# An attention layer with its output projection in rounded high and low parts, the next turn's first scores ahead of it, and a warm-up of TensorE

**Trace summary.** How to read it: one execution, slowest core, us unless ns; L and a number is a source line. 1 busy time by engine, 2 the same in 40 slices (tenths; PEclk the granted TensorE clock), 3 DMA queues, 4 the chain that set the end, 5 groups by cost and what they waited for, 6 DMA issues and landing times.

```text
span 836.8 us, 16398 instructions
## 1 busy us (share of the span) xinstructions
PE 776.7 (93%) x5968; PEld 702.9 (84%) x5968; DVE 527.8 (63%) x1404; ACT 476.3 (57%) x1292; POOL 263.3 (31%) x479
## 2 busy tenths in 40 slices
PE   0779999999999999999789999999989999999998
PEld 0679989898989989898668888878888888888987
DVE  5964454446464554755689887764688676675665
ACT  2635363544435453544189789997446656655654
POOL 7322020201011020202257455556293070070160
PEclk9989999999999999999999999999999999999999
DMA  8813333331414233435310020000220000000000
GB/s 227 228 27 77 86 77 76 86 77 53 94 35 104 48 77 76 86 76 160 93 39 2 2 59 11 20 2 2 67 85 1 20 0 20 20 1 1 20 1 20
DMA packets 37504, 47.22 MB, mean 56 GB/s; under 512 B 4720, under 2 KB 32624, under 8 KB 37424
## 3 DMA queue, kind: packets, MB, share of 16 engines
q1 hardware_dynamic: 35040, 42.42, 20.7%
q0 software_dynamic: 944, 2.16, 1.0%
q10 hardware_dynamic: 1440, 1.59, 0.9%
HBM read 30.43 MB, written 15.73 MB: 55 GB/s over the span
## 4 chain that ended last, share of the span: by engine, by line
PE 39%; ACT 4%; DVE 4%; POOL 2%; issue 1%; DMA 1%; SPq 0%; DVEq 0%; ACTq 0%
PE mix_ring L1392 12%; PE mix_scores L1407 8%; PE mix_scores L1408 4%; PE mix_ring L1334 2%; ACT mix_probs L1442 2%; PE mix_ring L1279 2%; PE mix_ring L1346 2%; PE mix_scores L1268 1%; PE mix_ring L1240 1%; PE mix_ring L1305 1%; POOL mix_probs L1174 1%; PE mix_ring L1296 1%; PE mix_ring L1347 1%; DMA stage<-in_w 1%; PE mix_ring L1311 1%
## 5 line engine op out<-in xcount | busy, mean ns | idle before, releaser
L496 POOL TENSOR_SCALAR attn_probs<-attn_probs,attn_inverse 128x128 f32<-128x128 f32 x128 | 48.6, 380 | 299.3 <-DVE attn_inverse L810 291.6
L1615 DVE TENSOR_TENSOR mix_hid_lo<-mix_gelu,mix_hid_hi 128x512 fp32r<-128x512 f32 x96 | 80.3, 838 | 67.2 <-ACT mix_hid_hi L1495 66.4
L1407 PE MATMUL mix_scores<-mix_w,mix_hid_hi 128*128 128x384 f32 x384 | 115.9, 359 | 0.2
L1491 ACT ACTIVATE mix_gelu<-mix_ring,mix_b 128x512 f32<-128x512 f32 x96 | 65.7, 685 | 86.0 <-PE mix_ring L1392 79.9
L1408 PE MATMUL mix_scores<-mix_w,mix_hid_lo 128*128 128x192 f32 x384 | 96.5, 251 | 0.0
L1174 POOL TENSOR_SCALAR mix_probs<-mix_probs,mix_inverse 128x128 f32<-128x128 f32 x192 | 72.2, 399 | 57.0 <-DVE mix_inverse L1573 57.0
L669 ACT ACTIVATE attn_probs<-ps_scores,attn_neg_max 128x128 f32<-128x128 f32 x128 | 45.4, 366 | 73.5 <-DVE attn_neg_max L806 73.5
L1407 PEld LDWEIGHTS mix_scores<-mix_w,mix_hid_hi 128*128 128x128 f32 x384 | 72.2, 188 | 5.3 <-DVE mix_hid_lo L1615 0.8
L1408 PEld LDWEIGHTS mix_scores<-mix_w,mix_hid_lo 128*128 128x128 f32 x384 | 73.1, 190 | 3.3
L1442 ACT ACTIVATE mix_probs<-mix_scores,mix_neg_max 128x128 f32<-128x128 f32 x192 | 67.9, 395 | 1.9 <-DVE mix_neg_max L1565 1.8
L1208 POOL TENSOR_SCALAR bias_part<-mix_b,mix_gates 128x192 f32<-128x192 f32 x64 | 38.3, 616 | 93.9 <-DVE mix_gates L1651 92.7
(11 more groups left out here) (301 smaller groups left out, 2348.9 us busy)
## 6 DMA issues: line engine op xcount, KB each, us to landing
v_rows<-attn_v_flat SPq DMA_DIRECT2D x16, 768.0 KB, 3.8
attn_v_rows<-v_rows SPq DMA_DIRECT2D x128, 96.0 KB, 3.8
stage<-in_w SPq DMA_DIRECT2D x5, 576.0 KB, 6.0
stage<-in_w SPq DMA_DIRECT2D x10, 192.0 KB, 3.3
stage<-in_w SPq DMA_DIRECT2D x5, 384.0 KB, 4.4
attn_stage_main<-in_w_qkv SPq DMA_DIRECT2D x2, 768.0 KB, 11.5
h_rows<-hin SPq DMA_DIRECT2D x8, 192.0 KB, 2.0
mix_h<-h_rows SPq DMA_DIRECT2D x4, 384.0 KB, 3.3
```

The lines of the kernel that those rows point to most:

```text
L496: last = nc.gpsimd.tensor_scalar(probs[:, n, j, :], probs[:, n, j, :], inverse[:, n, j:j + 1], float(D) ** -0.5, ALU.mult, ALU.mult)
L1407: nc.tensor.matmul(ps_out[:, b, 0:2 * D], hid_hi[:, i % 3, tile], w2[:, c, :, :], start=c == 0, stop=False)
L1491: nc.scalar.activation(gelu[:, i % 2, :], ring[:, bank("L1", i), :], ACT.Gelu, bias=b1[:, f * HC + c:f * HC + c + 1]).then_inc(chunk_read, 1)
L1615: nc.vector.tensor_tensor(hid_lo[:, i % 3, :], gelu[:, i % 2, :], raw(hid_hi[:, i % 3, :]), ALU.subtract).then_inc(lo_ready, 1)
```

**Timings so far.**

- time, median of 3 runs: 840.09 us
- the profiled execution's own time: 838.52 us
- its span: 836.8 us
- TensorE matmul busy: 776.7 us (93%)
- VectorE busy: 527.8 us (63%)
- ScalarE busy: 476.3 us (57%)
- GpSimd busy: 263.3 us (31%)
- first matmul: at 21.57 us
- TensorE waits for the normalised rows (`X`), 8 times: 31.1 us, the longest 21.6

**Computes.**

```python
h = token_embedding_with_layernorm(x, mask)              # 16 x 128 tokens of width 192
# attention on layernorm(h)
qkv = x @ W_qkv + b_qkv                                  # 192 -> 3 * 1536
q, k, v = (a.reshape(b, 8, n, 192) for a in split(qkv))  # a plain reshape: 8 groups of consecutive tokens
energy = jnp.einsum('bhqd,bhkd->bhqk', q, k)
attn = softmax(energy) / sqrt(192)
out = jnp.einsum('bhal,bhlv->bhav', attn, v).reshape(b, n, 8 * 192)
h = h + out @ W_proj + b_proj                            # 1536 -> 192
h = h + ffn(layernorm(h))                                # 12-head attention, dense layer, 4 experts
```

**Patch.**

- The projection's weights are split by GpSimd into `hi` (rounded to fp32r) and `lo` (the rest) and stand side by side. For each of 12 blocks of rows TensorE multiplies the high part of the mixed rows by both (384 columns) and the low part by `hi` (192 columns), in fp32r, instead of one fp32 matmul of 192 columns. The high parts of the mixed rows are written by ScalarE (`R`, and now `E` too), the low parts by VectorE (`R` new, `E` instead of its copy); `F` adds two halves of the result to the residual, one after the other.
- The weights are loaded after the last split of the q, k, v weights, on GpSimd's queue, and GpSimd splits them (2304 columns, two operations) ahead of the mixer's weights and of the first `I`.
- The first scores of the next turn (`U0`) stand in front of O4; for the first turn they are at the end of `WAY_IN`. `X0` moves behind `T0` and `S2`. `G2` moves from behind O6 to behind `G1`.
- Before its first transposes TensorE does 17 more of the identity, from the second step of the first norm on. ScalarE's high parts of the k weights come after `X0`.
- In `dense_rows` of the next layer the main transposes of both tiles come first, then the tail ones.

```diff
-        WAY_IN = (... " N0 N1 N2 N3 N4 N5 L0 X0 W0 L1 L2 V0 L3 V1 L4 V2 L5 Q0 Q1 L6 Q2 Q3 L7 Q4 Q5 L8 "
-                  + " ".join(f"A{EMBED_PARTS + i} Q{6 + 2 * i} Q{7 + 2 * i}" for i in range(EMBED_PARTS)))
-        TURN = """S0 +N0 +N1 S1 +N2 I0 -Z15 V3 +N3 +N4 +N5 V4 I1 V5 +X0 T0 S2 S3 T1 I2 M0 R0 +Q0 ...
-                  +B0 +Q6 +Q7 +B1 ... -G0 O0 *Z6 O1 M2 R2 -Z17 *Z7 O2 O3 F0 -H2 -G1 -Z18 *Z8 *Z9 +Q12 ...
-                  +B5 +Q17 *Z10 M3 E1 R3 -Z19 *Z11 +Q18 +B6 +Q19 +Q20 +B7 +Q21 +Q22 +B8 +Q23 *Z12 O4 *Z13 O5 *Z14 O6 -G2 O7 F1"""
+        WAY_IN = (... " N0 N1 N2 N3 N4 N5 L0 X0 W0 W1 L1 L2 V0 L3 V1 L4 V2 L5 Q0 Q1 L6 Q2 Q3 L7 Q4 Q5 L8 "
+                  + " ".join(f"A{EMBED_PARTS + i} Q{6 + 2 * i} Q{7 + 2 * i}" for i in range(EMBED_PARTS)) + " S0")
+        TURN = """+N0 +N1 S1 +N2 I0 -Z15 V3 +N3 +N4 +N5 V4 I1 V5 T0 S2 +X0 S3 T1 I2 M0 R0 +Q0 ...
+                  +B0 +Q6 +Q7 +B1 ... -G0 O0 *Z6 O1 M2 R2 -Z17 *Z7 O2 O3 F0 -H2 -G1 -G2 -Z18 *Z8 *Z9 +Q12 ...
+                  +B5 +Q17 *Z10 M3 E1 R3 -Z19 *Z11 +Q18 +B6 +Q19 +Q20 +B7 +Q21 +Q22 +B8 +Q23 *Z12 +U0 O4 *Z13 O5 *Z14 O6 O7 F1"""
...
+            if "S" in do:
+                do["U"] = lambda turn, *place: do["S"](turn + 1, *place)
...
-            pool.wait_ge(weights_lo[W_Q], VCUTS)
+            for w in (W_V, W_K, W_Q):
+                pool.wait_ge(weights_lo[w], VCUTS)
+            pool.dma_start(proj_raw[:, 0:CHUNKS, :], dram["w_proj_main"]...).then_inc(proj_raw_loaded, 16)
+            pool.dma_start(proj_raw[:, CHUNKS:KTILES, :], dram["w_proj_tail"]...).then_inc(proj_raw_loaded, 16)
+            pool.wait_ge(proj_raw_loaded, 32)
+            nc.gpsimd.tensor_scalar(w_out[:, :, 0, :], proj_raw[:, :, :], 1.0, 1.0, ALU.mult, ALU.mult).then_inc(proj_hi, 1)
+            pool.wait_ge(proj_hi, 1)
+            nc.gpsimd.tensor_tensor(w_out[:, :, 1, :], proj_raw[:, :, :], raw(w_out[:, :, 0, :]), ALU.subtract).then_inc(proj_lo, 1)
+            pool.wait_ge(proj_lo, 1)
...
+            def warm_up():
+                pe.wait_ge(ident_ready, 2)
+                pe.wait_ge(dve_step.sem, WARM_FROM)
+                for _ in range(WARM_TURNS):
+                    nc.tensor.transpose(ring[:, RING - 1, 0:P], keep["ident"][:, :], keep["ident"][:, :])
...
-                    w = w_out_main[:, c] if c < CHUNKS else w_out_pairs[:, c - CHUNKS]
-                    last = nc.tensor.matmul(out_of(b), mixed_rows[:, c, :], w, start=c == 0, stop=c == KTILES - 1)
+                    nc.tensor.matmul(out_of(b), mixed_hi[:, c, :], w_out[:, c, :, :], start=c == 0, stop=False)
+                    last = nc.tensor.matmul(out_of(b)[:, 0:D], mixed_lo[:, c, :], w_out[:, c, 0, :], start=False, stop=c == KTILES - 1)
...
+            def mains_low(turn, n, slot, hi, source):
+                dve.wait_ge(mains_hi.sem, mains_hi.at(turn, n))
+                if (turn, n) == (0, 0):
+                    dve.wait_ge(proj_lo, 1)
+                nc.vector.tensor_tensor(mains_of(n, mixed_lo), from_mixed(), raw(mains_of(n, mixed_hi)), ALU.subtract).then_inc(mains_taken.sem, 1)
...
-                nc.vector.tensor_tensor(h[:, t, :], out_of(b), h[:, t, :], ALU.add).then_inc(out_read.sem, 1)
+                nc.vector.tensor_tensor(h[:, t, :], out_of(b)[:, 0:D], h[:, t, :], ALU.add).then_inc(half_added.sem, 1)
+                dve.wait_ge(half_added.sem, half_added.at(turn, b))
+                nc.vector.tensor_tensor(h[:, t, :], out_of(b)[:, D:2 * D], h[:, t, :], ALU.add).then_inc(out_read.sem, 1)
```

More of the change, by code:

```diff
@@ L252, in attention @@
         w_q, w_k, w_v = keep["w_qkv"]
-        w_out_main, w_out_pairs = keep["w_proj"]
+        w_out = keep["w_proj"]
         b_qk = sb("b_qk", [P, 2 * QKV // P])
@@ L273, in attention @@
         v_rows = sb("v_rows", [P, UNIT, GROUPS, D])
-        mixed_rows = sb("mixed_rows", [P, KTILES, P])
+        mixed_hi = sb("mixed_hi", [P, KTILES, P], F32R)
         v_raw = v_rows[:, :, :, :].rearrange("p b g d -> p (b g d)")
         stage_base = aligned(nc.sbuf_base)
-        stage = [(sb(f"stage_main{i}", [P, QKV])[:, :], sb(f"stage_tail{i}", [TAIL, QKV])[:, :]) for i in range(2)]
+        sb("stage_space", [P, 2 * 3 * D + 3 * D])
+        mixed_lo = nc.alloc_sbuf_tensor_at("mixed_lo", [P, KTILES, P], F32R, offset=aligned(nc.sbuf_base))
+        sb("mixed_lo_space", [P, KTILES * P + 8])
+        assert 4 * KTILES * D <= nc.sbuf_base - stage_base
+        proj_raw = nc.alloc_sbuf_tensor_at("proj_raw", [P, KTILES, D], F32, offset=stage_base)
+        staged = lambda name, rows, at: nc.alloc_sbuf_tensor_at(name, [rows, QKV], F32, offset=at)[:, :]
+        stage = [(staged("stage_main0", P, keep["w_proj_base"]), staged("stage_tail0", TAIL, keep["w_proj_base"] + 4 * QKV)),
+                 (staged("stage_main1", P, keep["w_proj_base"] + 8 * QKV), staged("stage_tail1", TAIL, stage_base))]
         stage.append((v_raw[:, 0:QKV], v_raw[0:TAIL, QKV:2 * QKV]))
@@ L290, in attention @@
         ps_pairs = ps("ps_pairs", [P, 512])
+        WARM_FROM, WARM_TURNS = 2, 17
         QK_SLOTS = 2 * QKV // P
@@ L300, in attention @@
         HIS_OF = {"X": 2}
-        WAY_IN = (" ".join(f"A{i}" for i in range(EMBED_PARTS)) + " N0 N1 N2 N3 N4 N5 L0 X0 W0 L1 L2 V0 L3 V1 L4 V2 L5 Q0 Q1 L6 Q2 Q3 L7 Q4 Q5 L8 "
-                  + " ".join(f"A{EMBED_PARTS + i} Q{6 + 2 * i} Q{7 + 2 * i}" for i in range(EMBED_PARTS)))
-        TURN = """S0 +N0 +N1 S1 +N2 I0 -Z15 V3 +N3 +N4 +N5 V4 I1 V5 +X0 T0 S2 S3 T1 I2 M0 R0 +Q0 -Y0 -Y1 I3 -H0 +Q1 *Z0 +Q2 +Q3 *Z1 +Q4 +Q5 *Z2 M1 E0 R1 -H1 T2 T3 *Z3
-                  +B0 +Q6 +Q7 +B1 +Q8 +Q9 *Z4 +B2 +Q10 +Q11 +V0 +V1 *Z5 +V2 -Z16 -G0 O0 *Z6 O1 M2 R2 -Z17 *Z7 O2 O3 F0 -H2 -G1 -Z18 *Z8 *Z9 +Q12 +B3 +Q13 +Q14 +B4 +Q15 +Q16
-                  +B5 +Q17 *Z10 M3 E1 R3 -Z19 *Z11 +Q18 +B6 +Q19 +Q20 +B7 +Q21 +Q22 +B8 +Q23 *Z12 O4 *Z13 O5 *Z14 O6 -G2 O7 F1"""
+        WAY_IN = (" ".join(f"A{i}" for i in range(EMBED_PARTS)) + " N0 N1 N2 N3 N4 N5 L0 X0 W0 W1 L1 L2 V0 L3 V1 L4 V2 L5 Q0 Q1 L6 Q2 Q3 L7 Q4 Q5 L8 "
+                  + " ".join(f"A{EMBED_PARTS + i} Q{6 + 2 * i} Q{7 + 2 * i}" for i in range(EMBED_PARTS)) + " S0")
+        TURN = """+N0 +N1 S1 +N2 I0 -Z15 V3 +N3 +N4 +N5 V4 I1 V5 T0 S2 +X0 S3 T1 I2 M0 R0 +Q0 -Y0 -Y1 I3 -H0 +Q1 *Z0 +Q2 +Q3 *Z1 +Q4 +Q5 *Z2 M1 E0 R1 -H1 T2 T3 *Z3
+                  +B0 +Q6 +Q7 +B1 +Q8 +Q9 *Z4 +B2 +Q10 +Q11 +V0 +V1 *Z5 +V2 -Z16 -G0 O0 *Z6 O1 M2 R2 -Z17 *Z7 O2 O3 F0 -H2 -G1 -G2 -Z18 *Z8 *Z9 +Q12 +B3 +Q13 +Q14 +B4 +Q15 +Q16
+                  +B5 +Q17 *Z10 M3 E1 R3 -Z19 *Z11 +Q18 +B6 +Q19 +Q20 +B7 +Q21 +Q22 +B8 +Q23 *Z12 +U0 O4 *Z13 O5 *Z14 O6 O7 F1"""
         LAST, BEFORE_LAST, OTHERS = "-", "+*", "+"
@@ L355, in attention @@
         mixed = Signal(sem("mixed"), QUADS, lent=QUADS)
+        mains_hi, tails_hi, half_added = Signal(sem("mains_hi"), QUADS), Signal(sem("tails_hi"), UNIT), Signal(sem("half_added"), UNIT)
+        proj_raw_loaded, proj_hi, proj_lo = (sem(f"proj_{n}") for n in ("raw_loaded", "hi", "lo"))
         mains_taken = Signal(sem("mains_taken"), QUADS, lent=1)
@@ L438, in _ @@
             load_weights(W_Q)
-            for w, name in zip(keep["w_proj"], ("w_proj_main", "w_proj_tail")):
-                sp.dma_start(w[:, :, :], dram[name].rearrange("p (c n) -> p c n", n=D)).then_inc(keep["w_proj_loaded"], 16)
             move_v(0, -1, -1 - QK_SLOTS)
@@ L481, in _ @@
             pool.wait_ge(low_ready, 1)
-            pool.wait_ge(weights_lo[W_Q], VCUTS)
+            for w in (W_V, W_K, W_Q):
+                pool.wait_ge(weights_lo[w], VCUTS)
+            pool.dma_start(proj_raw[:, 0:CHUNKS, :], dram["w_proj_main"].rearrange("p (c n) -> p c n", n=D)).then_inc(proj_raw_loaded, 16)
+            pool.dma_start(proj_raw[:, CHUNKS:KTILES, :], dram["w_proj_tail"].rearrange("p (c n) -> p c n", n=D)).then_inc(proj_raw_loaded, 16)
+            pool.wait_ge(proj_raw_loaded, 32)
[3 more added lines that the diff above has]
+            pool.wait_ge(proj_lo, 1)
             for part, (to, of) in enumerate(((slice(0, P), slice(0, MAIN)), (slice(0, TAIL), slice(MAIN, D)), (slice(TAIL, P), slice(MAIN, D)))):
@@ L505, in _ @@
             turns({"I": normalise, "H": weight_his})
-        out_of = lambda b: ps_scores[:, b, :, :].rearrange("p j k -> p (j k)")[:, 0:D]
+        out_of = lambda b: ps_scores[:, b, :, :].rearrange("p j k -> p (j k)")[:, 0:2 * D]
         pairs_of = lambda part: ps_pairs[part, :].rearrange("p (g k) -> p g k", g=GROUPS)
@@ L513, in slot_free @@
                 wait_emptied(pe, turn, slot - RING)
+            def warm_up():
[3 more added lines that the diff above has]
+                    nc.tensor.transpose(ring[:, RING - 1, 0:P], keep["ident"][:, :], keep["ident"][:, :])
             def transposes(turn, _, slot, hi, source):
+                if slot < 0:
+                    warm_up()
                 pe.wait_ge(xn_ready.sem, xn_ready.at(turn, event_of(slot)))
@@ L611, in project_out @@
                     if b == 0:
-                        pe.wait_ge(keep["w_proj_loaded"], 32)
```

(38 more changed lines are left out.)

**Forecast.** TensorE was taken to bound the attention; losses of 18 + 8 + 2 + 3 against gains of 7 + 9.5 + 1 gave plus 13 us, taken as plus 8: 848 us, range 838 to 856, with a 0.73 chance of slower.

**After the run.** The edit cost 4.3% of the run time.

The changed kernel takes 874.28 us (median of 4 runs, 872.77 to 878.68) against 839.90 us of the kernel before (4 runs, 837.67 to 840.80): 34.4 us more, a ratio of 1.0427 with a 95% interval of 1.0402 to 1.0451. The profiled executions span 871.0 and 836.8 us, 34.2 us apart, and the traces are compared by these.

The account below looks back on a forecast made before the run.

Parts of the forecast that it names:

- TensorE's work: Output projection on TensorE: a tile takes 3.45 us instead of about 3.9, saving about 7 us over 16 tiles.
- the later transposes: Transposes of normalised rows, moved later in each turn: the 1.39 us wait goes in seven turns, saving about 9.5 us.
- The wait of the scores: At turn ends TensorE waits for VectorE to empty the last q projection: 3 us six times, 1 us once, about 18.
- The wait for two additions: A turn's second scores wait for both additions to the residual: about 1.1 us, seven times, about 8 us lost.
- The clock: missing: TensorE's clock behind its waits: the prediction had no term for a fall, so it added nothing.
- ScalarE and the ring behind the later transposes: In the turns, ScalarE and the ring come closer to their limit behind the moved transposes: 2 us lost.
- The last turn: Last turn before the next layer: no loss of its own predicted, only its part of the saved projection work.
- The start: Before the first turn GpSimd splits 2304 more columns, first scaling begins near 64 instead of 59.79: about 3 us lost.
- the warm-up: Extra identity matmuls on TensorE before its first transposes: give back at most 1 us.
- The sum: All terms over the kernel: 18 + 8 + 2 + 3 against 7 + 9.5 + 1, plus 13 us, taken as plus 8.
- that discount: Cut of the total from plus 13 to plus 8 us, for overlapping waits and partly vanishing waits for VectorE.

**Why the prediction was wrong.**

The main cause of the 34.4 us is the place of the next turn's first scores, ahead of the fifth step of the output projection. With that alone undone the changed kernel took 842.4 us instead of 874.3; with that alone added to the kernel before it took 867.3 us instead of 838.4. The scores need the last q projection emptied; VectorE empties it late, behind embedding steps in its queue, and TensorE, which used to do the output projection meanwhile, stands still: 2.73 us in six turns. With the last three embedding steps moved behind the scores this wait was 0.63 us and the time 853.4.

The forecast was 848 us, 838 to 856: slower, for this reason, but by 8 us where 34 were measured. Point by point:

- *TensorE's work.* The split projection was put at 0.29 us for a block, the later transposes at 1.4 us less waiting a turn. Both hold: the pairs of matmuls start 0.29 us apart, 3.46 us a tile instead of 3.90, and the transposes no longer wait. With the scores back at the turn's start a turn takes 45.4 us instead of 46.5.
- *The wait of the scores.* Put at 3 us in six turns and 1 us in the seventh; measured 2.73 and 0.64, 17.0 us in all.
- *The wait for two additions.* The second scores of a turn now wait for two additions to the residual. Put at 1.1 us a turn, measured 0.91, 6.4 us in all.
- *The clock: missing.* This is the step that failed by its mechanism. TensorE's waits were priced by their length alone, and a fall of its clock behind them at nothing. Behind four of six waits of 2.73 us the granted clock fell to half for 3.4 us of full work; these four turns took 6.8 us more in all than four turns without a fall. In the last turn a wait of 4.46 us was followed by 6.3 us of work at half clock, about 3 us more, counted with the last turn below. With the embedding steps moved the waits were 0.63 us, and from 100 to 400 us the clock stayed at 1.00. The kernel before, with single waits of 1.4 to 1.6 us in each turn, had no such fall there either. The Trainium skill ("TensorE: Matmul & The Clock Gate", section "What's actually happening") says that a monitor sets the clock by how busy TensorE has lately been, at one of two levels; the stretches at 0.50 are at the lower one.
- *ScalarE and the ring behind the later transposes.* Put at 2 us in all. From a turn's first mixing to its second it is 5.66 us instead of 4.69, so 0.97 us a turn and 6.8 in seven. VectorE takes the maxima of the turn's last quad only behind the low parts of the transposed rows, so ScalarE's exponentials and its copy of the probabilities come 1 us later, and TensorE stands 0.58 us for that copy. The 5.66 us stay with the scores back at the turn's start, and with the scores ahead alone the stretch is 4.69; that it is the moved transposes, and not the split projection, is read from the order in the timeline and was not run apart. In the seventh turn TensorE waits a further 0.9 us for VectorE to empty a k tail, in every kernel with the split projection and the later transposes.
- *The last turn.* Only the saved matmul time was counted for it, about 0.9 us. It lost 5.8: the low parts of the mixed rows queue on VectorE behind the next layer's norm and weight splits, the fifth projection step waited 4.46 us for them and ran at the low clock, and 1.73 us of waiting followed, where the kernel before waited once, 3.52 us. With one weight split of 1.35 us moved back behind that step its wait was 3.20 us and this stretch 2.6 us shorter.
- *The start.* Put at 3 us less up to 1 for the warm-up; the first mixing came 3.5 us later. The first scaling on GpSimd began at 64.42, as the forecast had it (near 64), but TensorE's loss did not come from there, so the right size is in part luck: 3.3 of the 3.5 us were lost ahead of the first scores, which began at 54.86 instead of 51.57. A VectorE addition that takes 0.56 us elsewhere took 5.27 while GpSimd subtracted for 5.21; in the kernel before it took 1.64 beside a subtraction of 1.71. The Trainium skill ("SBUF — State Buffer", section "Who interferes with whom") says that a VectorE instruction with two SBUF inputs contends with a GpSimd instruction that reads SBUF, and that their shared port pair is an exclusive lock; the pair agrees, as the addition ended 0.4 us after the subtraction. The warm-up did what it is for, the first v projection's fifteen matmuls took 4.0 us instead of 5.9, but that time came back as a longer wait before the first scores.
- *The sum.* The terms as written gave plus 13 (six waits of 3 us and one of 1 had been put at 18, not 19); 8 was taken, on the ground that neighbouring waits overlap and part of the wait for VectorE may fall away. The two waits measured 23.4 us against the 26 of their terms, so only half of that discount came true. With what was measured in each term's place the sum is 17.0 + 6.4 for the waits, 7.7 behind the transposes, 6.8 for the clock, 4.4 for the start and 6.7 for the last turn, against 7 for the projection and 9.5 for the transposes: 32.5 of the 34.2 us between the traces. (The start and the last turn stand here without the 0.9 us that each of them gained, as the 7 and the 9.5 contain that.) The remaining 1.7 us are not assigned.

So the reason was seen, and the size was missed by four things: the clock behind the waits, the last turn, the price of the later transposes, and a discount without a row behind it.

**What to carry to other kernels.**

Before moving work of the busiest engine ahead of other work of it, ask which engine delivers its input and when that delivery stands in *its* queue; the work that is passed over was the cover. A gap of TensorE like those of 2.2 to 2.7 us here should be priced with the chance of a slow stretch behind it (13 of 18 such gaps at turn ends in three kernels, 1.6 to 2 us each). With the scores back at the turn's start, the split projection and the later transposes made the seven turns 5.8 us shorter and lost more than that at the start and in the last turn. Where another engine gets more to do in each turn, walk the start and the last turn too, in which its queue holds other work.

**What the runs showed that was not expected.**

- The clock's fall did not come with every equal gap: waits of 2.73 us in the first and fifth of six turn ends were followed by full clock, and the same wait at the four others by half clock. In the kernel with the scores ahead alone it was five of six, with 2.24 us. In the kernel with one weight split of the last turn put back, whose other turns follow the same plan as the changed kernel's, it was four of six again, but the second, third, fifth and sixth, so the place in the plan does not pick them. What does was not tried.
- Shorter waits can be enough. With the scores back at the turn's start, a wait of 1.91 us in the last turn was followed by half clock; the same wait in the changed kernel, at 423.43 us, was not.
- Moving three small VectorE steps, the same work in the same turn, was worth 20.9 us of 874.3.
- The label "issue" stood at waits whose releaser the timeline shows clearly: VectorE's last q tail, 0.10 us ahead of TensorE's start.
